# First stage: opening chain over engines and queues, four transposition banks, weight splits in the second block

## The edit

Some loads are issued by ScalarE's queue and no longer by SyncE's. The rotation rows go from GpSimd to ScalarE, and ScalarE loads two function tables by small extra activations. Expert 0 is used where it is made; the choice of experts 2 and 3 goes into block 0's iteration; the biases of experts are made one by one. The turn uses four PSUM banks, two of them shared with projections. The low parts of `wq`, `wk`, `wv` are made in iteration 1. Projection 1 comes ahead of the expert product.

```diff
-SMALL, UP, TURN, ADA = 0, (1, 2), (3, 4), 5
+SMALL, UP, TURN, ADA = 0, (1, 2), (3, 4, 5, 6), 5
...
@@ -1283,16 +1284,34 @@
...
+        def table_turn(made, out, first, last, landed):
+            for semaphore, value in made:
+                sp.wait_ge(semaphore, value)
+            sp.dma_start(table_rows[:, first * D:last * D], rows[0:B, first:last, :].rearrange("b k d -> b (k d)")
+                         ).then_inc(out, DMA)
+            sp.wait_ge(out, DMA)
+            sp.dma_start(tables[:, 0:1, first:last, :].rearrange("p b k d -> p b (k d)"),
+                         table_rows[0:1, first * D:last * D].partition_broadcast(P)).then_inc(landed[0], DMA)
+
+        def later_tables(first, last, landed):
+            sp.dma_start(tables[:, 1:B, first:last, :].rearrange("p b k d -> p b (k d)"),
+                         table_rows[1:B, first * D:last * D].partition_broadcast(P)).then_inc(landed[1], DMA)
+
         def iteration(sp, n, b, half, project):
+            if not project:
+                load_rows(1)
+                load_transposed(2)
+                table_turn([(ada_made, 2)], ada_out, SCALE, SHIFT + 1, ada_tables_in)
+                later_tables(OWN, BETA + 1, rotation_in)
+                later_tables(SCALE, SHIFT + 1, ada_tables_in)
+                return
...
+            store_rows(n - 1, 1 - half)
...
@@ -1305,15 +1324,9 @@
...
-        weights.load(sp, 0)
-        load_transposed(0)
...
-        sp.dma_start(down_b[:, :], ins["L0_down_b"]).then_inc(biases_in, DMA)
-        sp.dma_start(up_b[:, :], ins["L0_up_b"].partition_broadcast(P)).then_inc(biases_in, DMA)
-        sp.dma_start(proj.qk_bias[:, 0:DC], ins["L2_bq"]).then_inc(biases_in, DMA)
-        sp.dma_start(proj.qk_bias[:, DC:2 * DC], ins["L2_bk"]).then_inc(biases_in, DMA)
         sp.wait_ge(index_made, 1)
         for b in range(B):
...
-        weights.load(sp, 1)
-        load_transposed(1)
         sp.dma_start(b_ada[0:B, :], ins["L2_b_ada"].partition_broadcast(B)).then_inc(ada_in, DMA)
         sp.dma_start(w_ada[:, :, :], ins["L2_W_ada"].rearrange("(c p) n -> p c n", p=P)).then_inc(ada_in, DMA)
...
+        load_transposed(1)
+        weights.load(sp, 1)
+        table_turn([(rotation_made, 8), (beta_made, 4)], rotation_out, OWN, BETA + 1, rotation_in)
         weights.load(sp, 2)
         weights.load(sp, 3)
...
@@ -1359,8 +1358,13 @@
...
-            pe.wait_ge(expert_staged, 2 * (b + 1))
-            product(pe, psum[:, SMALL, :], (expert[0][:, :], expert[1][:, :]), (hidden_h[:, :], hidden_l[:, :]),
+            if isinstance(b, int) and b == 0:
+                pe.wait_ge(expert_made, 1)
+                now = expert_h[:, 0, :], expert_l[:, 0, :]
+            else:
+                pe.wait_ge(expert_staged, 2 * b)
+                now = expert[0][:, :], expert[1][:, :]
+            product(pe, psum[:, SMALL, :], now, (hidden_h[:, :], hidden_l[:, :]),
...
@@ -1374,9 +1378,10 @@
         def turn(n, half):
             pe.wait_ge(rows_ready, TT * (n + 1))
             for c in range(DC):
-                need(pe, xt_low, n * DC + c - 1)
+                if c >= 2:
+                    need(pe, proj.values_out, 4 * (n - 1) + c)
                 for t in range(TT):
-                    mm = pe.transpose(psum[:, TURN[c % 2], P * t:P * (t + 1)],
+                    mm = pe.transpose(psum[:, TURN[c], P * t:P * (t + 1)],
                                       y[:, half, t, P * c:P * (c + 1)], ident[:, :])
                 mm.then_inc(turned, 1)
...
                 down_product(n + 1)
             if project:
                 project(0)
+                project(1)
             if follows(n, 1):
                 expert_product(n + 1, b if half + 1 < BPS else b + 1)
             if project:
-                for k in range(1, 12):
+                for k in range(2, 12):
                     project(k)
...
-                act.activation(proj.xt[0][0][:, c, :], psum[:, TURN[c % 2], :], ACT.Copy).then_inc(xt_high, 1)
...
+        def warm_table(which, function):
+            act.activation(warm[:, which:which + 1], ident[:, 0:1], function).then_inc(warmed, 1)
 
         def iteration(act, n, b, half, project):
             b_next = b if half + 1 < BPS else b + 1
@@ -1457,19 +1466,22 @@
                 deviation_of(n, 0)
                 weights.high_parts(act, 2)
                 take_hidden(n + 1)
+                take_mixed(n + 1, b_next)
+                deviation_of(n, 1)
+                weights.high_parts(act, 3)
                 split_input(n + 2)
-                take_mixed(n + 1, b_next)
-                weights.high_parts(act, 3)
-                deviation_of(n, 1)
                 return
...
                 take_hidden(n + 1)
             deviation_of(n, 0)
             project(0)
+            project(1)
+            if isinstance(n, int) and n == 1:
+                act.wait_ge(expert_biased, B)
             if follows(n, 1):
                 take_mixed(n + 1, b_next)
-            for k in range(1, 5):
+            for k in range(2, 5):
...
+        act.dma_start(x_t[:, :, :], ins["x_T"].rearrange("(c p) t -> p c t", p=P)[:, :, 0:TB]).then_inc(x_t_in, DMA)
+        weights.load(act, 0)
+        act.dma_start(down_b[:, :], ins["L0_down_b"]).then_inc(biases_in, DMA)
+        act.dma_start(up_b[:, :], ins["L0_up_b"].partition_broadcast(P)).then_inc(biases_in, DMA)
+        act.dma_start(proj.qk_bias[:, 0:DC], ins["L2_bq"]).then_inc(biases_in, DMA)
+        act.dma_start(proj.qk_bias[:, DC:2 * DC], ins["L2_bk"]).then_inc(biases_in, DMA)
         weights.high_parts(act, 0)
         split_input(0)
...
         act.activation(cosine[:, :], flipped[:, :], ACT.Sin).then_inc(sines_done, 1)
         act.wait_ge(sines_done, 1)
         act.activation(minus_sine[:, :], sine[:, :], ACT.Copy, scale=-1.0).then_inc(sines_done, 1)
+        act.wait_ge(ident_steps, 4)
+        warm_table(0, ACT.Gelu)
+        act.wait_ge(sines_done, 3)
+        act.wait_ge(affine_in, 2 * DMA)
+        for lane in range(4):
+            cos, sin = rotation(lane)
+            for target, source_lane, factor in ((OWN, lane, cos), (OTHER, lane ^ 1, sin)):
+                act.activation(lanes(rows[0:B, target, :])[:, :, lane], lanes(gamma[0:B, :])[:, :, source_lane],
+                               ACT.Copy, scale=factor).then_inc(rotation_made, 1)
...
         act.activation(emb_act[:, :, :], emb[:, :, :], ACT.Silu).then_inc(emb_done, 1)
         act.wait_ge(expert_biased, 1)
         take_mixed(0, 0)
+        warm_table(1, ACT.Sqrt)
         split_input(1)
         weights.high_parts(act, 1)
...
-        pool.wait_ge(expert_made, 1)
-        stage_expert(0, 0)
-        pool.wait_ge(sines_done, 3)
-        pool.wait_ge(affine_in, 2 * DMA)
-        for lane in range(4):
-            cos, sin = rotation(lane)
-            for target, source_lane, factor in ((OWN, lane, cos), (OTHER, lane ^ 1, sin)):
-                pool.tensor_scalar(lanes(rows[0:B, target, :])[:, :, lane],
-                                   lanes(gamma[0:B, :])[:, :, source_lane], factor, 1.0, ALU.mult, ALU.mult
-                                   ).then_inc(rotation_made, 1)
         pool.wait_ge(biases_in, 4 * DMA)
         bias_rows(0)
...
         def split_turned(n):
             for c in range(DC):
                 dve.wait_ge(xt_high, n * DC + c + 1)
-                dve.tensor_tensor(proj.xt[0][1][:, c, :], psum[:, TURN[c % 2], :],
+                dve.tensor_tensor(proj.xt[0][1][:, c, :], psum[:, TURN[c], :],
...
@@ -1624,47 +1642,62 @@
                                          in1=tables[:, b, SHIFT, :], op0=ALU.mult, op1=ALU.add
                                          ).then_inc(rows_ready, 1)
 
+            second = isinstance(n, int) and n == 1
             need(dve, turned, (n - 1) * DC)
             need(dve, rows_stored, DMA * TT * (n - 1))
             take(0)
             take(1)
             if project:
                 split_turned(n - 1)
+            if second:
+                weights.low_parts(dve, 1)
             take(2)
             take(3)
             variance(0)
+            if first:
+                split_input(1)
+            if second:
+                weights.low_parts(dve, 2)
             if project and follows(n, 1):
                 split_hidden(n + 1)
             low(0)
             inverse_deviation(0)
-            if isinstance(n, int) and n < 2:
-                dve.wait_ge(rotation_in[n], DMA)
+            if first:
+                dve.wait_ge(rotation_in[0], DMA)
             rotate(0, 1)
             if first:
-                weights.low_parts(dve, 2)
                 take_ada()
-            elif follows(n, 1):
+            if second:
+                weights.low_parts(dve, 3)
+                dve.wait_ge(expert_biased, B)
+            if project and follows(n, 1):
                 split_mixed(n + 1, b_next)
             rotate(1, 2)
             low(3)
+            rotate(2, 4)
             if first:
                 split_hidden(n + 1)
```

(61 more changed lines are left out.)

## The program it belongs to

```python
# L0: A = 128, E = 16; idx is one domain for each batch
hidden = gelu(x @ down_W.T + down_b)
hidden = where(valid, hidden @ expert_W[idx].T + expert_b[idx], hidden) + domain_emb[idx]
x = layernorm(hidden @ up_W.T + up_b + x) * ln_gamma + ln_beta
# L1: ct, st, cp, sp: cosines and sines of theta[b], phi[b]; x0..x3: every fourth number
x = stack([x0*ct + x1*st, -x0*st + x1*ct, x2*cp + x3*sp, -x2*sp + x3*cp])
# L2, its beginning
scale, shift = split(silu(sin_emb(timestep)) @ W_ada + b_ada)
x = layernorm(x) * (1 + scale) + shift
q, k, v = x @ Wq + bq, x @ Wk + bk, x @ Wv + bv
```

## Baseline

| | us |
|---|---|
| median of 3 runs (4321.53 to 4330.65) | 4322.04 |
| profiled execution, its own time | 4325.52 |
| span of its profile | 4323.4 |
| TensorE matmul busy in the span | 3997.8 (92%) |
| VectorE busy | 2604.8 (60%) |
| ScalarE busy | 2086.2 (48%) |
| GpSimd busy | 1669.6 (39%) |

### One profiled run, no edit

How to read it: one execution, slowest core, us unless ns; L and a number is a source line. 1 busy time by engine, 2 the same in 40 slices (tenths; PEclk the granted TensorE clock), 3 DMA queues, 4 the chain that set the end, 5 groups by cost and what they waited for, 6 DMA issues and landing times. The chain is left out here.

```text
span 4323.4 us, 79774 instructions
## 1 busy us (share of the span) xinstructions
PE 3997.8 (92%) x25128; PEld 3006.6 (70%) x25192; DVE 2604.8 (60%) x5327; ACT 2086.2 (48%) x3808; POOL 1669.6 (39%) x1531
## 2 busy tenths in 40 slices
PE   3999799999999979999999799899999969999999
PEld 2777566666666648888888577665555658888887
DVE  7888488888888864333332333488888844333332
ACT  3332488887888852111111222488888822111121
POOL 1110588888888742222222000255555511111111
PEclk7999899999999989999999899999999979999999
DMA  5776999999999960110010477523232230000000
GB/s 186 251 252 255 337 340 328 342 329 318 336 331 333 324 223 20 39 32 30 30 32 10 144 277 275 207 102 142 100 144 100 106 137 30 30 30 30 30 30 20
DMA packets 388046, 714.67 MB, mean 165 GB/s; under 512 B 32068, under 2 KB 184644, under 8 KB 387672
## 3 DMA queue, kind: packets, MB, share of 16 engines
q1 hardware_dynamic: 387672, 710.16, 46.3%
HBM read 517.07 MB, written 192.98 MB: 164 GB/s over the span
## 5 line engine op out<-in xcount | busy, mean ns | idle before, releaser
L2196 DVE TENSOR_TENSOR ff_act_l<-ff_act_full,ff_act_h 128x512 fp32r<-128x512 f32 x256 | 220.0, 859 | 991.8 <-POOL ff_act_h L2164 991.8
L551 POOL TENSOR_TENSOR bias<-bias,mask 128x1024 f32<-128x1024 f32 x384 | 812.5, 2151 | 8.1 <-DMA bias<-bias 5.9
L2131 ACT ACTIVATE ff_act_full<-psum,ff_b 128x512 f32<-128x512 f32 x256 | 176.6, 690 | 1243.3 <-PE psum L92 1243.3
L444 DVE CUSTOM_DVE_ANT_0 shifted<-psum,bias 128x1024 f32<-128x1024 f32 x512 | 620.5, 1212 | 59.7 <-PE psum L376 48.4
L2164 POOL TENSOR_SCALAR ff_act_h<-ff_act_full 128x512 fp32r<-128x512 f32 x256 | 161.6, 631 | 1236.8 <-ACT ff_act_full L2131 1236.8
L498 ACT ACTIVATE weights<-shifted,least 128x1024 f32<-128x1024 f32 x512 | 589.8, 1152 | 89.3 <-DVE least L444 80.6
L386 PE MATMUL psum<-ident,weights 128*128 128x128 f32 x4096 | 557.0, 279 | 9.1 <-ACT weights L498 5.5
L386 PEld LDWEIGHTS psum<-ident,weights 128*128 128x128 f32 x4096 | 445.0, 141 | 163.4 <-issue 132.1
L1015 POOL TENSOR_SCALAR normal<-weights,inverse 128x896 f32<-128x896 f32 (+7 forms) x512 | 380.3, 746 | 322.3 <-DVE inverse L936 235.4
L961 ACT ACTIVATE weights<-shifted,least 128x896 f32<-128x896 f32 (+7 forms) x512 | 396.9, 776 | 83.7 <-DVE least L917 69.0
L917 DVE CUSTOM_DVE_ANT_0 shifted<-psum,ahead 128x896 f32<-128x896 f32 (+7 forms) x512 | 381.4, 745 | 58.6 <-PE psum L836 40.6
(11 more groups left out here) (218 smaller groups left out, 7072.7 us busy)
## 6 DMA issues: line engine op xcount, KB each, us to landing
bias<-bias SPq DMA_DIRECT2D x512, 512.0 KB, 5.7
k_stack<-k_stack_rows SPq DMA_DIRECT2D x128, 512.0 KB, 7.1
q_stack_rows<-out_h SPq DMA_DIRECT2D x128, 256.0 KB, 2.4
q_stack_rows<-out_l SPq DMA_DIRECT2D x128, 256.0 KB, 2.5
k_stack_rows<-out_h SPq DMA_DIRECT2D x128, 256.0 KB, 2.8
k_stack_rows<-out_l SPq DMA_DIRECT2D x128, 256.0 KB, 2.8
q_pair<-q_stack_rows SPq DMA_DIRECT2D x64, 512.0 KB, 6.4
q_stack<-q_stack_rows SPq DMA_DIRECT2D x64, 512.0 KB, 6.7
```

The costliest lines, as they stand in the source:

```text
L444: dve.tensor_tensor_reduce(out=shifted[:, u % 2, :], in0=psum[:, bank:bank + 2, :].rearrange("p b n -> p (b n)"), in1=bias[:, u % RING, :] ...
L551: pool.tensor_tensor(bias[:, u % RING, :], bias[:, u % RING, :], mask[:, tile, :], ALU.add).then_inc(summed, 1)
```

## Forecast, written ahead of the run

The prediction added up block starts on VectorE, nearly gapless there, with TensorE's own work of about 45 us as a block's floor. Opening 16 us plus turn 25 us made 41 us, so 4281 us, 8 times in 10 between 4264 and 4300.

## Timing with the edit

New time over old: 0.9892, so faster.

The changed kernel took 4276.65 us (median of 4 runs, 4273.38 to 4281.06), the kernel before 4323.14 us on the same chip: ratio 0.9892, 95% interval 0.9878 to 0.9906, so 46.5 us faster. The profiled execution has a span of 4275.9 us (4323.4 before).

A forecast was written before the change was run, and what follows sets the result against it.

The forecast's parts named there:

- Opening: First stage's opening chain: block 0 starts at 26 to 27 us, block 1 23 us earlier; net 16 us by block 2.
- The three splits in block 1: Low parts of wq, wk, wv on VectorE, moved out of block 0, return in block 1 at 6.9 us.
- Turn: TensorE's 3.1 us wait for xt_l goes with four banks: block about 46.2 us, 3.6 us less, 25 us over seven.
- TensorE's own work of about 45 us as the floor of a block: In steady blocks of the first stage, TensorE's own work, about 45 us, is the least a block can take.
- The way to a slower time: Loads on two queues delay one another, splits hold up projections, VectorE stays the limit: about 4333 us; chance of slower 0.02.

## Afterwards

### Why the prediction was right, and where its terms were off

The forecast was 4281 us, 41 us less than before: 16 us from the opening and 25 us from the turn, the transposes of finished rows on TensorE. Measured: 4276.65 us, 46.5 us less. The main cause of the gain is the turn on four PSUM banks: with the banks alone on the kernel before it took 4296.4 us for 4324.95 us, 28.5 us less, and with two banks put back in the kernel after it took 4311.7 us, with the 3.1 us wait of TensorE for `xt_l`, VectorE's low part of the rows just turned, back in each block.

- Opening, forecast 16 us by the start of block 2, without the turn. The sum came out: with opening and splits alone block 2 started 15.4 us earlier (125.95 for 141.31 us), and the time was 14.4 us less. This was in part luck, as two steps inside it missed and nearly cancelled.
  - Block 1 was to start 23 us earlier, and started 18.5 us earlier (73.75 for 92.20 us). The miss lies ahead of block 0, which was to start at 26 to 27 us and started at 30.10 us in the kernel after. One reason is `x_t`: it was to come 3 to 4 us earlier from a second queue. It did land about 4.5 us earlier (issued at 0.75 us and 6.5 us on its way, for 3.86 and 7.9 us), but its rounding stood behind the down and up weights, and VectorE's own chain began at 7.83 us for 3.97 us, as the indices landed later. With the loads put back on one queue block 0 started at 30.87 us, against 30.10 to 30.80 us in five kernels with the loads moved. Another is the order on VectorE: eight rows of the early tables now stand ahead of `mixed_l`. ScalarE had finished `mixed_h` at 24.94 us, `mixed_l` began at 27.16 us, and TensorE waited 3.79 us for it.
  - The three splits in block 1 were put at their full 6.9 us. Block 1 grew by 3.1 us with two banks and by 6.3 us with four. Other work moved in that block too, but the splits themselves are most of it: with them moved to block 0 in the kernel after, block 1 was 6.0 us shorter.
- Turn, forecast 3.6 us a block, 25 us. Mechanism right, size too small. Four banks alone gave 4.2 us a block (49.3 to 45.1 us) and 28.5 us. The forecast started from a block of 49.8 us, where blocks 2 to 7 took 49.3 us, and expected 46.2 us. It counted the transposes and VectorE's waits. It did not count the clock: behind the wait of 3.1 us the granted clock fell to 0.50, and in the block from 141.31 us six up matmuls ran at half speed, 0.42 us apart for 0.23 us, 1.2 us in all. With four banks alone the granted clock in 200 to 300 us was 1.00 for 0.94, and TensorE's waits of up to 1.3 us for `hidden_l` left it there.
- TensorE's own work of about 45 us as the floor of a block: wrong, this step failed. Busy time before, 91.70 us in 100 us of blocks of 49.3 us, does make 45 us, but it holds matmuls at the lower clock. In the kernel after, a block takes 43.9 us, and 96.25 us busy in 100 make 42.3 us of work.
- Projection 1 ahead of the expert product had no term. With the old order put back in the kernel after it took 4287.4 us (ratio 0.9913, interval 0.9896 to 0.9929, beside 0.9892, 0.9878 to 0.9906). The intervals overlap, but the steady blocks show it: 45.2 for 43.9 us, where kernels of the same order agree within 0.1 us, through a 1.2 us wait of TensorE for `hidden_l` and a 1.9 us wait of VectorE for projection 1. With two banks the same order gave nothing (4311.7 us with it, 4310.5 us without).
- The way to a slower time, two queues that delay one another and splits that hold up projections, happened in part (the late indices, the 6.3 us) and was far too small to matter beside the banks.

The parts do not add up exactly. Opening alone and banks alone move block 7 by 16.2 and 25.3 us, 41.5 us in sum; both together, with the old order, move it by 37.1 us. Of the 4.4 us between, 3.3 us lie in block 1, where VectorE waited 5.1 us with two banks and 2.2 us with four, so that less of the splits was hidden. The order then adds 8.5 us, for 45.6 us in all; 0.7 us of these stand at the start of block 0, ahead of any change of order, and are the scatter of one opening. The forecast had neither the loss nor the order, and they work against each other.

### What to carry to other kernels

A wait of TensorE can be worth more than its length: look at the spacing of the matmuls behind it, and take a floor of busy time only from a stretch at the full clock. Where two engines hand buffers to each other in order, price each reordering on the schedule that the other changes leave: the order of projection 1 was worth nothing with two banks and 1.3 us a block with four, and work that was partly hidden in waits costs more once the waits are gone. A load moved ahead on a second queue is worth only what its consumer's other inputs allow.

### What the runs showed of the hardware

A large load on one queue can hold up small ones on another. With the 1 MB `x_t` issued on ScalarE's queue at 0.75 us, three loads of 2 KB each (indices, steps and frequencies), issued on SyncE's queue at the same times as before (0.76 to 1.67 us), landed 3.5, 5.8 and 6.1 us after their issue, for 2.3, 2.2 and 2.3 us, and VectorE began at 7.83 us for 3.97 us. With `x_t` behind them on one queue again it began at 3.96 us. No run here tells the second queue from the earlier issue of the large load.

GpSimd slows VectorE. While GpSimd adds the biases to rows, from 19.42 us for 5.43 us, VectorE's small operations are stretched, in the kernel after:

```profile
22.38 1.34 DVE L1777 TENSOR_SCALAR early_table_rows<-early_beta,cosine 4x128 f32<-4x128 f32 x1
23.76 1.33 DVE L1778 SCALAR_TENSOR_TENSOR early_table_rows<-early_beta,sine,early_table_rows 4x128 f32<-4x128 f32 x1
25.02 0.32 DVE L1777 TENSOR_SCALAR early_table_rows<-early_beta,cosine 4x128 f32<-4x128 f32 x1
```

The same operation takes 1.34 us beside GpSimd and 0.32 us once GpSimd is done. The Trainium skill, page "SBUF — State Buffer", section "SBUF: two separate sides", says that the two engines share one pair of ports, which for some of VectorE's operations one engine holds for a whole instruction while the other blocks; the trace agrees, as a 0.32 us operation lasts about as long as one of GpSimd's four (5.43 us / 4 = 1.36 us). This collision was there before the change too, on `hidden_l` (3.32 us at 23.68 us). In the kernel after, the first two table rows lose 1.9 us to it (1.33 us for 0.43 us in the second) ahead of `mixed_l`, so it is part of why block 0 started 3 to 4 us later than forecast.
